# Identity products at idle places of TensorE, a shorter gate, and an end in four pieces

## What was changed

Products of the identity are put in at 14 new places of the prologue, and more of them at places that had some; ahead of the transpose of the last sums there is one instead of eight. The cube of the gate takes two operations instead of three, and the gate's product with the softmax weight is formed ahead of the wait for the tanh. The setup's own semaphore is folded into another chain's. The last four slots become two pieces of two slots; the diagonals of the last two are written by VectorE as before, in a piece of their own.

```diff
-        PIECES = (..., (SLOTS - SP, SLOTS - SP // 2), (SLOTS - SP // 2, SLOTS))
+        PIECES = (..., (SLOTS - SP, SLOTS - SP // 2), (SLOTS - SP // 2, SLOTS - 2), (SLOTS - 2, SLOTS))
...
-                line.did(v.tensor_tensor(g1[:, slots], xd[:, slots], xd[:, slots], ALU.mult))
-                line.settle()
-                line.did(v.tensor_scalar(g2[:, slots], g1[:, slots], 0.044715, 1.0, ALU.mult, ALU.add))
+                line.did(v.scalar_tensor_tensor(g1[:, slots], xd[:, slots], 0.044715, xd[:, slots], ALU.mult, ALU.mult))
                 line.settle()
-                v.tensor_tensor(g3[:, slots], g2[:, slots], xd[:, slots], ALU.mult).then_inc(u_ready, 1)
+                v.scalar_tensor_tensor(g3[:, slots], g1[:, slots], 1.0, xd[:, slots], ALU.add, ALU.mult).then_inc(u_ready, 1)
...
-                dve.wait_ge(th_ready, at(t, CHUNKS, c + 1))
-                line.did(v.scalar_tensor_tensor(g4[:, slots], th[:, slots], 1.0, xd[:, slots], ALU.add, ALU.mult))
-                line.settle()
-                v.tensor_tensor(val[:, slots], g4[:, slots], w_now[:, slots], ALU.mult).then_inc(val_ready, 1)
+                line.did(v.tensor_tensor(g4[:, slots], xd[:, slots], w_now[:, slots], ALU.mult))
+                dve.wait_ge(th_ready, at(t, CHUNKS, c + 1))
+                line.settle()
+                v.scalar_tensor_tensor(val[:, slots], th[:, slots], 1.0, g4[:, slots], ALU.add, ALU.mult).then_inc(val_ready, 1)
...
             turn_sums(1)
-            keep_busy(8, SOLVE[1][1])
+            keep_busy(1, SOLVE[1][1])
             turn_sums(2)
...
             def last_up(n):
-                if n == 2:
-                    keep_busy(8, SOLVE[1][1])
+                if n == 3:
+                    keep_busy(5, SOLVE[1][1])
...
                 queries(0, 0)
-                keep_busy(5, SOLVE[1][1])
+                keep_busy(6, SOLVE[1][1])
                 turn_keys(0, 0)
...
-                keep_busy(2, SOLVE[1][1])
+                keep_busy(3, SOLVE[1][1])
                 turn_queries(0, 0)
...
                 pe.wait_ge(x_moved, 2)
-                keep_busy(1)
+                keep_busy(2)
                 select_rows(0, 0, 0)
...
                 outputs(0, 0)
+                keep_busy(3, 1)
                 project_out(0, 0)
...
                 feed_in(0)
+                keep_busy(6, SOLVE[1][1])
                 score_queries(1, 0, 0)
...
                 select_rows(1, 0, 1)
+                keep_busy(3, 1)
                 turn_norm(0, 3)
+                keep_busy(2, 1)
                 keys_beta(0, 1)
...
                 values(2, 0)
+                keep_busy(2, UP)
                 select_rows(0, 1, 0)
                 select_rows(0, 1, 1)
                 score_queries(0, 1, 1)
+                keep_busy(3, UP)
...
                 turn_group(3)
+                keep_busy(3, SOLVE[1][1])
                 key_products(0, 0)
...
                 product_queries(0, 1)
+                keep_busy(5, SOLVE[1][1])
                 key_products(0, 2)
...
                 key_products(0, 3)
+                keep_busy(8, SOLVE[1][1])
                 pe.wait_ge(scores_used, at(0, 4, 3))
...
                 score_queries(2, 0, 1)
+                keep_busy(2, SOLVE[0][1])
                 solve_first(2, 0, 0)
                 queries(1, 1)
                 solve_off(2, 0, 0)
+                pe.wait_ge(x_moved, 4)
+                keep_busy(1)
...
                 keys_beta(3, 0)
+                keep_busy(2, UP)
                 queries(3, 0)
...
                 values(3, 0)
+                keep_busy(7, UP)
...
                 outputs(1, 1)
+                keep_busy(3, UP)
                 project_out(1, 1)
...
                 feed_in(2)
+                keep_busy(4, UP)
                 select_rows(3, 0, 0)
```

More of the change, by code:

```diff
@@ L85 @@
 EARLY_SUMS = 2
-LAST_NORMED = 12
+SETUP_STEPS = 3
+LAST_NORMED = SETUP_STEPS + 12
 EARLY_SQUARED, EARLY_NORMED = (4, 11), (8, 14)
@@ L202, in build @@
         xd = sb("xd", [P, SLOTS])
-        g1, g2 = sb("g1_", [P, SLOTS]), sb("g2_", [P, SLOTS])
+        g1 = sb("g1_", [P, SLOTS])
         g3, g4 = sb("g3_", [P, SLOTS]), sb("g4_", [P, SLOTS])
@@ L239, in build @@
         stored, h_loaded = sem("stored"), sem("h_loaded")
-        setup_done = sem("setup_done")
         norm_ready = [None, None] + [sem(f"norm_ready{n}") for n in range(2, NORMS)]
@@ L283, in build @@
         out_ready = sem("out_ready")
-        PIECES = ((SLOTS - 2 * SP, SLOTS - SP), (SLOTS - SP, SLOTS - SP // 2), (SLOTS - SP // 2, SLOTS))
+        PIECES = ((SLOTS - 2 * SP, SLOTS - SP), (SLOTS - SP, SLOTS - SP // 2), (SLOTS - SP // 2, SLOTS - 2), (SLOTS - 2, SLOTS))
         def at(t, a_tile, n):
@@ L363, in _, with end_part @@
                 sum_scales(n)
+            def end_part(s):
+                if s >= SLOTS - 2:
+                    return 1
+                return 0 if s >= SLOTS - SP // 2 else s // SP
             for t in range(TILES):
@@ L372, in _ @@
                     for s in range(CS * c, CS * (c + 1)):
-                        landed = got[0] if t == LAST and s >= SLOTS - SP // 2 else got[s // SP]
+                        landed = got[end_part(s)] if t == LAST else got[s // SP]
                         pool.indirect_dma_start(
@@ L434, in _ @@
             scale_sums(1)
-            act.wait_ge(group_steps, 1)
+            act.wait_ge(group_steps, SETUP_STEPS + 1)
             _, last_sum, _ = SUMS[EARLY_SUMS]
@@ L558, in last_diagonals @@
                     act.wait_ge(up_done, at(LAST, PARTS, PARTS - 3 + n))
-                for s in range(first, end if n < 2 else end - 2):
+                for s in range(first, end):
                     last = nc.scalar.activation(diag[:, s // SP % 2, s % SP, :], ident, ACT.Copy, scale=val[:, s:s + 1])
@@ L876, in _ @@
             for dst in (ekc_t, eq_t):
-                v.memset(dst[:, :, :, :], 0.0).then_inc(setup_done, 1)
+                group_line.did(v.memset(dst[:, :, :, :], 0.0))
             dve.wait_ge(mask_landed, 64)
@@ L904, in _ @@
                     dve.wait_ge(consts_landed, 16)
-                    v.tensor_copy(inv[:, :, :], id8.unsqueeze(1).broadcast_to([P, H, N8])).then_inc(setup_done, 1)
+                    group_line.did(v.tensor_copy(inv[:, :, :], id8.unsqueeze(1).broadcast_to([P, H, N8])))
             last_sum_norm()
-            dve.wait_ge(setup_done, 3)
             def layer_norms(*norms):
@@ L1124, in cube @@
                 dve.wait_ge(dotted, at(t, SLOTS, CS * (c + 1)))
-                line.did(v.tensor_tensor(g1[:, slots], xd[:, slots], xd[:, slots], ALU.mult))
+                line.did(v.scalar_tensor_tensor(g1[:, slots], xd[:, slots], 0.044715, xd[:, slots], ALU.mult, ALU.mult))
                 line.settle()
-                line.did(v.tensor_scalar(g2[:, slots], g1[:, slots], 0.044715, 1.0, ALU.mult, ALU.add))
-                line.settle()
-                v.tensor_tensor(g3[:, slots], g2[:, slots], xd[:, slots], ALU.mult).then_inc(u_ready, 1)
+                v.scalar_tensor_tensor(g3[:, slots], g1[:, slots], 1.0, xd[:, slots], ALU.add, ALU.mult).then_inc(u_ready, 1)
             def gate(t, c):
                 line = gate_line
+                slots = slice(CS * c, CS * (c + 1))
+                line.did(v.tensor_tensor(g4[:, slots], xd[:, slots], w_now[:, slots], ALU.mult))
                 dve.wait_ge(th_ready, at(t, CHUNKS, c + 1))
-                slots = slice(CS * c, CS * (c + 1))
-                line.did(v.scalar_tensor_tensor(g4[:, slots], th[:, slots], 1.0, xd[:, slots], ALU.add, ALU.mult))
                 line.settle()
-                v.tensor_tensor(val[:, slots], g4[:, slots], w_now[:, slots], ALU.mult).then_inc(val_ready, 1)
+                v.scalar_tensor_tensor(val[:, slots], th[:, slots], 1.0, g4[:, slots], ALU.add, ALU.mult).then_inc(val_ready, 1)
             def last_dots(n):
@@ L1143, in last_dots @@
                 dve.wait_ge(dotted, at(LAST, SLOTS, first))
-                dve.wait_ge(got[(PARTS - 2, PARTS - 1, 0)[n]], (16 * SP * TILES, 16 * SP * LAST + 8 * SP, 16 * SP * TILES + 8 * SP)[n])
+                dve.wait_ge(got[(PARTS - 2, PARTS - 1, 0, 1)[n]], 16 * (SP * TILES, SP * LAST + SP // 2, SP * TILES + 2, SP * TILES + 2)[n])
                 for s in range(first, end):
@@ L1163, in last_gate @@
                 slots, line = slice(first, end), gate_line
+                line.did(v.tensor_tensor(g4[:, slots], xd[:, slots], w_now[:, slots], ALU.mult))
                 dve.wait_ge(th_ready, at(LAST, CHUNKS, CHUNKS + n))
-                line.did(v.scalar_tensor_tensor(g4[:, slots], th[:, slots], 1.0, xd[:, slots], ALU.add, ALU.mult))
                 line.settle()
-                v.tensor_tensor(val[:, slots], g4[:, slots], w_now[:, slots], ALU.mult).then_inc(val_ready, 1)
+                v.scalar_tensor_tensor(val[:, slots], th[:, slots], 1.0, g4[:, slots], ALU.add, ALU.mult).then_inc(val_ready, 1)
             def end_diagonals():
```

(12 more changed lines are left out.)

## What the kernel has to compute

```python
h = tok(x, weight, bias, mask)            # einsum "bg,egp->bep" with weight * mask, G = 5000
h = h + attn(layernorm(h), ...)           # two fast-weight (delta rule) layers with an FFN between, H = 8, D = 64
h = h + ffn(layernorm(h), Wq, bq, keys, w_down_embed, w_up_embed)

def ffn(queries, ...):                    # product-key experts, K = 8 of each of H = 8 heads
    qh = q_tok @ Wq.T + bq
    s, idx = top_k(sub_scores, K)
    best_s, best_pos = top_k(all_scores, K)
    w_down, w_up = w_down_embed[indices], w_up_embed[indices]     # 64 rows of each for every token
    x = gelu(einsum('nd,nhkd->nhk', q_tok, w_down))               # tanh form
    return einsum('nhkd,nhk->nd', w_up, x * softmax(best_s))
```

## Baseline

| what | value |
|---|---|
| time, median of 3 runs | 891.78 us (891.29 to 891.93) |
| profiled execution: its own time, its span | 892.56 us, 890.8 us |
| TensorE busy, mean granted clock | 660.8 us (74%), 0.847 |
| VectorE busy | 645.9 us (73%) |
| ScalarE busy | 386.0 us (43%) |
| GpSimd busy, of it the gathers | 519.8 us (58%), 493.8 us in 512 |
| first gather starts, last gather starts | 231.45 us, 881.75 us |

### One profiled run, no edit

The page is one execution under the profiler, slowest core; times in us unless marked ns, Lnnn a source line. Parts: engine busy times, 40 slices in busy tenths (PEclk is TensorE's granted clock), DMA queues, the critical chain, the costliest instruction groups (busy, mean ns, idle before and its releaser), DMA issues.

```text
span 890.8 us, 15493 instructions
## 1 busy us (share of the span) xinstructions
PE 660.8 (74%) x4914; PEld 572.3 (64%) x4914; DVE 645.9 (73%) x2921; ACT 386.0 (43%) x1471; POOL 519.8 (58%) x548
## 2 busy tenths in 40 slices
PE   2877788799688878787887888789867867453227
PEld 1766677568577767766876777668657747353226
DVE  3898956866888997887887788788875765481323
ACT  0001136265346375545655555655452562151235
POOL 0004420000477777777777777777777777777774
PEclk9999999888797899797978888897988677676658
DMA  9999970000133333333333333333333333333332
GB/s 360 414 416 415 409 252 8 1 1 1 56 106 106 103 107 101 106 106 106 103 104 105 104 106 104 102 107 105 101 107 107 104 104 105 105 105 107 106 105 79
DMA packets 35164, 119.07 MB, mean 134 GB/s; under 512 B 8963, under 2 KB 11403, under 8 KB 34699
## 3 DMA queue, kind: packets, MB, share of 16 engines
q0 software_dynamic: 24576, 67.14, 25.8%
q1 hardware_dynamic: 9788, 46.38, 13.0%
q10 hardware_dynamic: 720, 4.57, 1.4%
HBM read 117.01 MB, written 1.05 MB: 133 GB/s over the span
## 4 chain that ended last, share of the span: by engine, by line
POOL 29%; PE 25%; DVE 16%; issue 11%; DMA 9%; ACT 8%; SPq 0%; PEld 0%; POOLq 0%; PEldq 0%; DVEq 0%; ACTq 0%
POOL ring L374 28%; DMA ring<-weight 8%; PE ps L1691 6%; PE ps L1764 4%; PE ps L1659 4%; PE ps L1753 2%; ACT mask_mem L545 2%; PE ps L1622 2%; ACT eqk L470 2%; PE ps L1578 1%; DVE ring L899 1%; PE ps L1743 1%; DVE mask_mem L1117 1%; PE ps L1725 1%; DMA ring<-table,idx_all 1%
## 5 line engine op out<-in xcount | busy, mean ns | idle before, releaser
L374 POOL DMA_INDIRECT ring<-table,idx_all x512 | 493.8, 964 | 270.2 <-issue 153.2
L1764 PE MATMUL ps<-ring,mask_mem 128*128 128x128 f32 x992 | 142.7, 309 | 59.3 <-ACT mask_mem L545 59.2
L545 ACT ACTIVATE mask_mem<-fc_sb,val 128x128 f32<-128x128 f32 x496 | 151.4, 405 | 71.0 <-DVE val L1138 52.9
L1764 PEld LDWEIGHTS ps<-ring,mask_mem 128*128 128x128 f32 x992 | 139.0, 225 | 64.1 <-ACT mask_mem L545 61.1
L1117 DVE SCALAR_TENSOR_TENSOR mask_mem<-ring,q_now 128x128 f32<-128x128 f32 x496 | 111.7, 287 | 82.3 <-DMA ring<-table,idx_all 81.9
L1578 PE MATMUL ps<-ring,x_mem 128*64 128x128 f32 x1248 | 77.7, 281 | 19.1 <-DVE ring L899 16.0
L470 ACT ACTIVATE eqk<-ps,nmax 128x64 f32<-128x64 f32 x256 | 76.3, 340 | 35.0 <-DVE nmax L949 35.0
L1578 PEld LDWEIGHTS ps<-ring,x_mem 128*64 128x64 f32 x1248 | 69.5, 140 | 27.3 <-DVE ring L899 23.2
L1691 PEld LDWEIGHTS ps<-rhs_v,t8t 128*128 128x128 f32 x512 | 69.8, 213 | 25.9 <-issue 14.2
L899 DVE TENSOR_TENSOR ring<-ring,mask_mem 128x1792 f32<-128x1792 f32 (+1 forms) x42 | 77.7, 1888 | 11.2 <-DMA ring<-weight 11.1
L1691 PE MATMUL ps<-rhs_v,t8t 128*128 128x128 f32 (+1 forms) x512 | 73.4, 296 | 16.4 <-DVE t8t L1018 9.2
(11 more groups left out here) (169 smaller groups left out, 1163.3 us busy)
## 6 DMA issues: line engine op xcount, KB each, us to landing
ring<-weight SPq DMA_DIRECT2D x20, 1664.0 KB, 11.1
ring<-table,idx_all POOLq DMA_INDIRECT x512, 2.8
ring<-weight SPq DMA_DIRECT2D x6, 832.0 KB, 9.8
mats<-packed ACTq DMA_DIRECT2D x1, 2820.0 KB, 13.5
mask_mem<-mask SPq DMA_DIRECT2D x1, 2496.0 KB
x_mem<-x_t SPq DMA_DIRECT2D x1, 1248.0 KB
ring<-weight SPq DMA_DIRECT2D x1, 896.0 KB, 9.1
mats<-packed ACTq DMA_DIRECT2D x1, 845.0 KB, 4.7
```

The lines of the kernel that those rows point to most:

```text
L374: pool.indirect_dma_start(out=rows_got[:, s, :], out_offset=None, in_=table, in_offset=bass.IndirectOffsetOnAxis(ap=idx_all[:, t, s:s + 1] ...
L545: last = nc.scalar.activation(diag[:, m % 2, k, :], ident, ACT.Copy, scale=val[:, s:s + 1])
L1764: last = mm(bank(UP, 0, P), diag[:, m % 2, k, :], rows_got[:, s, P:2 * P], start=(s == 0), stop=(s == SLOTS - 1))
```

## Measured

New time over old: 0.9937, so faster.

The changed kernel takes 887.25 us (median of 5 runs, 885.59 to 888.65) against 891.78 us of the kernel before, timed beside it. The medians differ by 4.5 us. The ratio is 0.9937, 95% interval 0.9917 to 0.9956, which is 5.6 us less (3.9 to 7.4). The profiled execution took 887.76 us, its span is 886.0 us (890.8 before).

The account below looks back on a forecast made before the run. GpSimd's 512 gathers at 1.25 us each were taken to set the end, their start hanging on the prologue's chain; 4.5 + 1.0 + 1.1 + 1.0 = 7.6 us less gave 884.3 us, range 880 to 889.

Parts of the forecast that it names:

- The clock: Prologue, 172 to 182 and 198 to 206 us: fillers keep TensorE's clock up; 4.5 us of 6.8 us TensorE time.
- TensorE carries two thirds of the chain: Prologue's low-clock stretches: TensorE's share of the chain, about two thirds, used to get 4.5 us from 6.8 us.
- the sixteen instructions of 3.52 us: Solve in the prologue's low-clock stretch: sixteen instructions took 3.52 us there and 1.95 us later.
- Shorter sums: Prologue, between two transposes: seven products cut, so ScalarE's second copy starts without its 1.07 us idle; 1.0 us.
- The end: Tail behind the last gather: last piece of two slots instead of four, fewer dots and products; 1.1 us.
- The steady steps: Steady steps, waits totalling 4.2 us: shorter cube and gate lift load from VectorE; 1.0 us, an estimate.
- The strongest danger: Prologue: clock falls anyway and 25 added products land on the chain; 6.1 us more, about 895.8 us; slower 0.06.
- The index list of tile 1: Ready only about 1.4 us before tile 1's first gather; earlier gain counts only if VectorE's chain moves as much.

## Review

### Why the prediction was right in direction and range, and where it missed

The main cause of the outcome is that GpSimd's first gather starts 5.9 us earlier, at 225.55 instead of 231.45 us, most of it (4.6 us) because TensorE keeps the full clock in the prologue, and that the chain of gathers hands its start on to the end. That was shown by moving the start alone: with 25 identity products instead of one ahead of the last sums' transpose, the first gather came 8.4 us later in the trace and the kernel took 7.7 us (5.5 to 9.9) more, and was then no faster than the kernel before (893.23 against 891.9 us). It is shown for kernels with the new gate; with the old one less of an early start came through (below).

- **The clock was said to give 4.5 us.** It gave 4.6 us in the trace. The granted clock, 0.66 from 172 to 182 us and 0.57 from 198 to 206 us, is 1.00 in both. With nothing but the change's 30 identity products ahead of the first gather, the first gather came at 226.88 us, 4.6 us early. Of this, 2.4 us came at the first stretch, and it came alike in every trace: from the solve at 151.61 us to the one at 185.43 us it takes 33.8 us in the kernel before and in the two variants without added products (one with the new gate and end alone, one with the shorter sums alone), and 31.4 to 31.7 us in all five kernels that have the products and no block of 25 ahead of them. The other 2.2 us vary from trace to trace: in these two variants the second low stretch cost 0.3 and 0.7 us, and with the shorter sums alone a third one (granted clock 0.50 from 218 to 222 us, 1.00 in the kernel before) cost 1.3 us more. So without the products the low clock took 4.6, 4.4 and 2.7 us in three traces. The row of one execution was taken for the usual case, and that it came out at 4.6 us is partly luck; what the term is worth in the median isn't shown. The working had two soft places: that TensorE carries two thirds of the chain stood on no row (it came out at 4.6 of 6.8 us), and the sixteen instructions of 3.52 us were set beside a later group of 1.95 us, where the same group takes 2.27 us at the full clock.
- **The Trainium skill on this.** "TensorE: Matmul & The Clock Gate", Part 1, says that the same kernel counts 6, 11 or 14 matmuls at the low clock depending on the phase of the clock gate at the kernel's start. The traces show a variation of that kind in mid-kernel: what a low stretch cost at one place of the same prologue code differed by 1.9 us (2.2 us in the kernel before, 0.3 us with the new gate and end alone).
- **Shorter sums were said to give 1.0 us.** They gave 1.3 us in the trace. With that edit alone the first solve behind them started 1.4 us early (150.25 against 151.61 us), but the time, 892.0 us, ratio 0.9997 (0.9978 to 1.0016), is too coarse to show it.
- **The end was said to give 1.1 us.** From the last gather's start to the end it takes 7.6 instead of 9.05 us, 1.4 us less, in the kernel after and with gate and end alone (ratio 0.9987, 0.9968 to 1.0006).
- **The steady steps were said to give 1.0 us by the lighter cube and gate.** In the traces this step failed. In the kernel after, it takes 2.5 us more than before from the first gather's start to the last's (652.8 against 650.3 us). Over all traces the four kernels with the old gate have 650.3 to 652.8 us, mean 651.3, and the five with the new one 649.9 to 652.8 us, mean 651.6: no gain. The waits for products that free rows are shorter on the whole, 2.4 to 5.0 us with the new gate and 4.2 to 7.9 us with the old. But the gathers themselves take longer, 494.8 to 496.3 us with the new gate and 493.5 to 494.3 us with the old. The times say otherwise: putting the old gate back into the kernel after gave a ratio of 0.9968 (0.9952 to 0.9983) instead of 0.9937, 2.8 us more (0.5 to 5.0), of which the end explains 0.4 us. Each trace is one execution, so this stays open.
- **The strongest danger was said to be that the clock falls all the same and the products land on the chain.** The danger was counted with 25 products, 6.1 us, but the change adds 30 ahead of the first gather, 7.3 us by the same 0.244 us each. Half of it was seen, with the 24 more products ahead of the last sums' transpose: with all fillers there, and the chain 5.4 us later, the granted clock fell to 0.51 from 178 to 182 us and the chain lost another 3.0 us. The products themselves cost nothing where it can be read: from the solve at 200.81 us to the first gather, where 16 added products run, it takes 24.74 us, and 24.75 us in the kernel before without them.
- **The index list of tile 1, feared to hold the gathers back,** did not: it was ready at 304.1 us, 3.9 us ahead of the 65th gather, which starts at 307.99 instead of 313.00 us, 5.0 us early.

The terms came to 7.6 us (891.8 - 7.6 is 884.2, not the 884.3 that was given), and the kernel gained 4.5 us by the medians and 5.6 us (3.9 to 7.4) by the ratio. In the profiled pair the missing part is the steady steps: 1.0 us expected of them, 2.5 us lost.

One thing stays unexplained. With the old gate an early start gave less than it should. The 30 early products alone start the gathers 4.6 us earlier and shorten the kernel by 1.2 us (0 to 2.4). The kernel after with the old gate put back starts them 6.0 us earlier, ends 1.0 us faster behind the last gather, and gains 2.9 us (1.5 to 4.3) over the kernel before. With the new gate the same sum is 7.3 us for the kernel after, which gained 5.6 us (3.9 to 7.4), and 7.0 us without the nine products near 154 and 163 us, which gained 4.4 us (2.7 to 6.1). These leads are read against one execution of the kernel before, whose mean clock of 0.847 is low for it (0.847 to 0.867 in 65 others), so all of them may be 1 to 2 us too large: with the same prologue, the kernel with only the new gate and end started its gathers at 229.81 us. That brings the kernels with the new gate into line and leaves a shortfall with the old gate. The trace with the early products alone loses 2.5 us between first and last gather, with 7.9 us of waits, and 1.75 us at the end, where the last gather landed 0.9 us late and TensorE had meanwhile fallen to the low clock. Whether that is usual for the kernel was not tried.

### What to carry to other kernels

Find the engine that, once started, runs at its own pace to the end (here 512 gathers at 1.25 us each), and work on what delays its start; in the kernels with the new gate a microsecond there was nearly a microsecond of the kernel, and with the old gate less. Identity products as fillers on TensorE paid here where it carries the chain behind an idle place, and whether a set of them held the clock depended on when the chain got there: after any change ahead of them, read the granted clock again. A low stretch in one profile is one draw; compare it across several variants before it is put in a sum.

### What was not expected of the hardware

- The same identity products held the granted clock at 1.00 through the solve of tile 1 when it began at 175.55 us, and not when 24 more products in front made it begin 6.8 us later, at 182.36 us, where its eight instructions took 1.81 instead of 1.08 us.
- GpSimd's gathers depend a little on what VectorE does. Of 512, 55 to 66 took 0.97 us or more in the four kernels with the old gate, and 69 to 85 in the five with the new one, though the latter keep VectorE busy for less time (638.0 us in the kernel after, 645.9 us in the kernel before). In the kernel after, 68 of 512 gathers took over 0.99 us: 16 of the 21 beside which VectorE ran the product L1091 (256 or 512 elements, both inputs in SBUF), 29 of the 125 beside the dot products L1122 (also two inputs in SBUF), and 23 of the other 366. The Trainium skill, "GPSIMD Engine Reference", section 1, says that GpSimd shares its interfaces to SBUF with VectorE and contends with instructions that have two SBUF inputs, as L1091 and L1122 have; these shares agree with it. But all 16 ran beside the reduction L1094 right behind L1091 too, and the five that ran beside L1091 and not L1094 were none of them long. That the two inputs are the cause here was argued from coincidence, not isolated.
- The last gather landed 2.7 to 2.8 us after its start in eight traces and 3.7 us after it in one, that of the kernel before with the 30 early products alone.
